# Attention's biases in two parts and another order of loads at its end, in a fused attention and feed-forward kernel

**Profiler page.** One profiled execution on the slowest core, in us unless ns is written; L12 is line 12 of the kernel. 1 busy time (PEld: TensorE's weight loads), 2 busy tenths in 40 slices (PEclk: granted clock), 3 DMA queues, 4 the chain that ended last, 5 costly groups with the idle time before them and its releaser, 6 DMA issues.

```text
span 1743.8 us, 23313 instructions; the slowest of 8 cores (1725.6 to 1743.8 us)
## 1 busy us (share of the span) xinstructions
PE 1644.6 (94%) x6672; PEld 1194.6 (69%) x6672; DVE 1207.9 (69%) x1428; ACT 1164.8 (67%) x2016; POOL 2.5 (0%) x7
## 2 busy tenths in 40 slices
PE   6998999998998997898999999999899999999996
PEld 2675555654654654577888888886678888888874
DVE  2677889889889895366655675586855675567467
ACT  1656879889888896375665566577675566556453
POOL 0000000000000000000000000000000000000000
PEclk9998999999999998999999999999999999999998
DMA  8545320003104135242533333272162333233112
GB/s 246 140 104 138 99 71 13 22 17 99 33 16 129 48 83 142 78 117 60 104 103 87 97 106 91 73 188 58 48 173 87 89 114 95 83 90 105 32 55 97
DMA packets 82661, 158.21 MB, mean 91 GB/s; under 512 B 19028, under 2 KB 27236, under 8 KB 82536
## 3 DMA queue, kind: packets, MB, share of 16 engines
q1 hardware_dynamic: 80232, 152.53, 31.9%
q10 hardware_dynamic: 2304, 4.20, 0.8%
HBM read 131.36 MB, written 16.88 MB: 85 GB/s over the span
## 4 chain that ended last, share of the span: by engine, by line
PE 79%; DVE 6%; ACT 5%; issue 4%; DMA 3%; SPq 1%; ACTq 0%; DVEq 0%
PE psHa L872 12%; PE psHb L872 12%; PE psOb L888 11%; PE psOa L888 11%; PE psSb L750 3%; PE psSa L750 3%; PE psUb L762 3%; PE psUa L762 3%; PE psUa L763 3%; PE psUb L763 3%; PE psYb L805 2%; PE psYa L801 2%; DVE eB L1127 1%; ACT xr L1470 1%; DMA w1f<-w1p 1%
## 5 line engine op out<-in xcount | busy, mean ns | idle before, releaser
L1127 DVE SCALAR_TENSOR_TENSOR eB<-eA,xr 128x1024 fp32r<-128x1024 f32 x256 | 311.1, 1223 | 39.7 <-ACT eA L1474 20.0
L872 PE MATMUL psHb<-zt,w1m 128*128 128x512 f32 x1024 | 245.4, 397 | 7.0 <-DVE w1m L1114 4.2
L872 PE MATMUL psHa<-zt,w1m 128*128 128x512 f32 x1024 | 245.2, 396 | 2.7 <-DVE r L1245 1.8
L1176 DVE SCALAR_TENSOR_TENSOR ht<-ht,hf 128x1024 fp32r<-128x1024 f32 x64 | 78.4, 1225 | 235.0 <-ACT ht L1544 235.0
L872 PEld LDWEIGHTS psHb<-zt,w1m 128*128 128x128 f32 x1024 | 193.4, 189 | 54.7 <-issue 9.0
L872 PEld LDWEIGHTS psHa<-zt,w1m 128*128 128x128 f32 x1024 | 193.5, 189 | 49.9 <-issue 4.2
L1514 ACT ACTIVATE hf<-evb,z1cols 128x128 f32<-128x128 f32 x500 | 158.5, 388 | 20.7 <-DVE ht L1176 20.7
L1447 ACT ACTIVATE w1t<-evb,z1cols 128x128 f32<-128x128 f32 x512 | 163.0, 390 | 12.6 <-DVE w1f L1110 12.4
L1470 ACT ACTIVATE xr<-psSa,Ub 128x1024 f32<-128x1024 f32 x128 | 143.5, 1121 | 37.2 <-PE psSa L750 35.4
L888 PE MATMUL psOa<-ht,w2A 128*128 128x512 f32 x480 | 152.4, 399 | 5.2 <-DVE r L1188 5.2
L1470 ACT ACTIVATE xr<-psSb,Ub 128x1024 f32<-128x1024 f32 x128 | 143.4, 1120 | 19.8 <-PE psSb L750 14.0
(11 more groups left out here) (213 smaller groups left out, 2667.1 us busy)
## 6 DMA issues: line engine op xcount, KB each, us to landing
w1f<-w1p SPq DMA_DIRECT2D x64, 512.0 KB, 4.2
w2f<-w2p SPq DMA_DIRECT2D x128, 256.0 KB, 2.7
wqs<-wq SPq DMA_DIRECT2D x16, 512.0 KB, 8.8
xf<-xT SPq DMA_DIRECT2D x16, 512.0 KB, 5.5
wos<-woT SPq DMA_DIRECT2D x16, 512.0 KB, 3.8
xqb<-xT SPq DMA_DIRECT2D x32, 256.0 KB, 4.8
z1d<-xqb SPq DMA_DIRECT2D x32, 256.0 KB, 4.8
zt<-z1d SPq DMA_DIRECT2D x16, 512.0 KB, 6.2
```

What stands on the lines that cost most here:

```text
L872: mm = e.matmul(half_(h_bank(k), half), w, half_(z_(c, second), half), start=(c == 0 and second == 0), stop=(c == DC - 1 and second == 1))
L1127: e.scalar_tensor_tensor(eB[:, ss], eA[:, ss], -(CS - 1.0), xr[:, ss], op0=ALU.mult, op1=ALU.add).then_inc(v_eb)
L1176: e.scalar_tensor_tensor(h_(n % 8, 1), h_(n % 8, 0), -(CS - 1.0), hf[:], op0=ALU.mult, op1=ALU.add).then_inc(v_h)
```

**Starting point.**

| what | value |
|---|---|
| time, median of 3 (lowest) | 1747.53 us (1741.3 us) |
| the profiled execution: time / span of its slowest core | 1745.35 us / 1743.8 us |
| spans of its eight cores | 1725.6 to 1743.8 us |
| mean granted TensorE clock of its cores | 0.983 to 0.988 |
| TensorE matmuls busy | 1644.6 us (94%) |
| VectorE busy | 1207.9 us (69%) |
| ScalarE busy | 1164.8 us (67%) |
| chain that ended last, by engine | PE 79%, DVE 6%, ACT 5%, issue 4%, DMA 3% |
| weight-tile loads `w1f<-w1p`, median from issue to landing | 4.2 us |

**Computes.**

```python
def layernorm(x):                      # no gain, eps = 1e-5, over the last axis
    m = mean(x); v = var(x)
    return (x - m) / sqrt(v + 1e-5)

def attn(x):                           # 8 heads of 256, latent of 64 shared by k and v
    q = (x @ Wq.T).reshape(b, t, 8, 256)
    kv = x @ Wkv_down.T
    k = (kv @ Wk_up.T).reshape(b, t, 8, 256)
    v = (kv @ Wv_up.T).reshape(b, t, 8, 256)
    a = softmax(einsum('bqhd,bkhd->bhqk', q, k) / 16)
    return einsum('bhqk,bkhd->bqhd', a, v).reshape(b, t, 2048) @ Wo.T

def ffn(x):                            # hidden width 4096
    lt = x[:, 1:17]; even, odd = lt[:, ::2], lt[:, 1::2]
    m1 = (even[:, :4, :, None] * odd[:, :4, None, :]).reshape(b, 4096, 1024)
    m2 = (even[:, 4:, :, None] * odd[:, 4:, None, :]).reshape(b, 1024, 4096)
    h = gelu(x @ W1.T + scale * einsum('bsd,bhd->bsh', x, m1) + b1)
    return h @ W2.T + scale * einsum('bsh,boh->bso', h, m2) + b2

x = layernorm(x + attn(x))             # x: (8, 2048, 1024) float32
x = layernorm(x + ffn(x))
```

**Patch.** Start of attention: the biases of tiles 0 to 11 (blocks 0 to 2) are computed while tiles 13 to 15 run; those of tiles 12 to 15 are computed in attention's first steps. The first scores wait for tiles 0 to 13 only, and each block's scores for the moves of that block only. Buffers that live at the start of attention are placed elsewhere. End of attention: the second W1 tile is split ahead of the last column tile of `zt`; the load of the last `zt` tile, of W1 tiles 2 and 3 go ahead of the residual rows `xqb` of the last block and of the store before them; the residual adds stand in another order around the fold of W1 tile 4.

```diff
@@ SBUF: A1, A2, wkvA, wkvB, kvf, sqk, xf, xA now ahead of sqp, qpm, kpm, kmx, ..., q2st, xB
@@ sync_program
+        e.wait_ge(v_ub, 4)
         load_xqb(0, 0)
         load_xqb(0, 1)
...
                 if r == 60:
                     store_z1(NQB - 2, 0)
-                if r == 62:
-                    load_xqb(NQB - 1, 0)
-                    store_z1(NQB - 2, 1)
         load_z(0, DC - 1)
+        load_w1(2)
         move_u(NQB * H - 1)
-        load_w1(2)
         spread_r(4 * NQB - 1)
+        load_w1(3)
+        load_xqb(NQB - 1, 0)
+        store_z1(NQB - 2, 1)
         load_xqb(NQB - 1, 1)
...
-                if k + 3 < NTB * HCN:
+                if 0 < k < NTB * HCN - 3:
                     load_w1(k + 3)
@@ tensor_program
+        def spread_bias(part, bank, n0, n1):
+            e.wait_ge(v_u, 2 * part + 2)
+            if part == 0:
+                e.wait_ge(v_vt, 4)
+            idb = idn[:]
+            for par in range(2):
+                row = bass.AP(tensor=idb.tensor, offset=idb.offset + par, ap=[[128, 2], [0, 128]])
+                mm = e.matmul(bank[:, par * 16 + n0:par * 16 + n1], row, qpm[:, n0:n1], start=True, stop=True)
+            mm.then_inc(pe_ub)
...
                 if n > 0:
                     q_norm(n - 1)
+                if n == 15:
+                    spread_bias(0, P[5], 0, 12)
...
-        q_norm(15)
-        e.wait_ge(v_u, 2)
-        e.wait_ge(v_vt, 4)
-        idb = idn[:]
-        for par in range(2):
-            row = bass.AP(tensor=idb.tensor, offset=idb.offset + par, ap=[[128, 2], [0, 128]])
-            mm = e.matmul(P[5][:, par * 16:(par + 1) * 16], row, qpm[:], start=True, stop=True)
-        mm.then_inc(pe_ub)
@@ scores(u)
             if u == 0:
                 e.wait_ge(v_kB, 8)
+                e.wait_ge(a_qq, 42)
+                e.wait_ge(v_q2, 28)
+            if u == 1:
                 e.wait_ge(a_qq, 48)
-                e.wait_ge(v_km, 1)
+                e.wait_ge(v_q2, 32)
+            if u % 64 == 0:
                 for p in range(4):
-                    e.wait_ge(s_q2[p], 128)
-                e.wait_ge(v_ub, 2)
+                    e.wait_ge(s_q2[p], 32 * (qi + 1))
...
         scores(0)
+        q_norm(15)
         scores(1)
...
+            if u == 3:
+                spread_bias(1, P[6], 12, 16)
@@ vector_program
+        def half_sums(part, n0, n1):
+            q = qpm[:, n0:n1]
+            e.tensor_scalar(q, q, kmx[:, 0:1], 0.5, op0=ALU.add, op1=ALU.mult).then_inc(v_u)
+            e.wait_ge(v_u, 2 * part + 1)
+            e.tensor_scalar_min(q, q, U_CLAMP).then_inc(v_u)
+        def bias_evict(part, bank, n0, n1):
+            b3 = bank[:, 0:32].rearrange("p (a n) -> p a n", n=16)[:, :, n0:n1]
+            e.wait_ge(pe_ub, part + 1)
+            e.tensor_scalar_mul(Ub[:].rearrange("p (a n) -> p a n", n=16)[:, :, n0:n1], b3, -1.0).then_inc(v_ub)
+            e.tensor_scalar(Ubc[:].rearrange("p (a n) -> p a n", n=16)[:, :, n0:n1], b3, -1.0, -LN_CS,
+                            op0=ALU.mult, op1=ALU.add).then_inc(v_ub)
...
+                if n == 15:
+                    bias_evict(0, P[5], 0, 12)
                 q_second(n)
...
+                    if tb == NQB - 1:
+                        e.wait_ge(v_nm, 17)
+                        e.reduce_max(kmx[:], kpm[:], axis=AX.X).then_inc(v_km)
+                        e.wait_ge(v_km, 1)
+                        half_sums(0, 0, 12)
-        q_max(15)
-        (reduce_max of kmx, the two operations on qpm, Ub and Ubc for all 16 tiles)
@@ vector_program, steps of attention
+            if u == 1:
+                q_max(15)
+                e.wait_ge(v_nm, 20)
+                half_sums(1, 12, 16)
+            if u == 4:
+                bias_evict(1, P[6], 12, 16)
...
         split_w1(0)
-        split_z(0, DC - 1)
         fold_w1(1, 0)
         fold_w1(1, 1)
         recip(4 * NQB - 1)
         split_w1(1)
+        split_z(0, DC - 1)
@@ vector_program, F1 tiles
-                if k + 3 < NTB * HCN and not split_late(k):
+                if k + 3 < NTB * HCN and not split_late(k) and k != 1:
                     fold_w1(k + 3, 0)
...
                 if k == 1:
                     residual(NQB - 1, 2)
+                    residual(NQB - 1, 3)
+                    fold_w1(4, 0)
+                    residual(NQB - 1, 4)
...
-                    for d in range(3, DC):
+                    for d in range(5, DC):
                         residual(NQB - 1, d)
@@ scalar_program
+            if u == 64 * (NQB - 1):
+                e.wait_ge(v_ub, 4)
...
         split_w1(0)
-        split_z(0, DC - 1)
         outer_w1(1, 0)
         evict_u(NQB * H - 1)
         outer_w1(1, 1)
         split_w1(1)
+        split_z(0, DC - 1)
```

More of the change, by code:

```diff
@@ L242, in build_nc @@
     QS = sb(es_kv, "QS", [128, H * T], F32R, "right")
+    A1 = sb(es_p, "A1", [128, DC * 512], F32R, "right")
+    A2 = sb(es_p, "A2", [128, DC * 512], F32R, "right")
+    wkvA = sb(es_p, "wkvA", [128, DC * 128], F32R, "right")
+    wkvB = sb(es_p, "wkvB", [128, DC * 128], F32R, "right")
+    kvf = sb(es_p, "kvf", [64, 512], F32, "right")
+    sqk = sb(es_p, "sqk", [128, 512], F32R, "right")
+    xf = sb(es_p, "xf", [128, 3 * 1024], F32, "right")
+    xA = sb(es_p, "xA", [128, 2 * DC * 512], F32R, "right")
+    sqp = sb(es_p, "sqp", [128, 512], F32R, "right")
     qpm = sb(es_p, "qpm", [2, 16], F32, "right")
@@ L250, in build_nc @@
     q2st = sb(es_p, "q2st", [128, 4 * 512], F32R, "right")
-    A1 = sb(es_p, "A1", [128, DC * 512], F32R, "right")
-    A2 = sb(es_p, "A2", [128, DC * 512], F32R, "right")
-    xA = sb(es_p, "xA", [128, 2 * DC * 512], F32R, "right")
     xB = sb(es_p, "xB", [128, 2 * DC * 512], F32R, "right")
[L255 to L260, removed]
     P = [ps(es_p, f"P{'abcdefgh'[i]}", [128, 512]) for i in range(8)]
```

**Effect.** The edit saved 0.62% of the run time.

The changed kernel took 1734.09 us (median of 8 runs), the kernel before in the same rounds 1744.74 us. The ratio is 0.9938, with a 95% interval of 0.9916 to 0.9961: 10.65 us faster, within 2%. The forecast had counted from a median of 1747.53 us, so 2.8 us of the distance to its 1731 us had gone with the base.

A forecast was written before the change was run, and what follows sets the result against it. TensorE was taken as the limit over most of the span (94% busy), except at two seams of attention. The terms 5 + 4 + 6.5 + 1.5 = 17 us off 1747.5 gave a forecast of 1731 us, range 1723 to 1741 us.

The forecast's parts named there:

- The third idle stretch: Last output projection: TensorE idles 6.61 us while VectorE waits 7.34 us for W1 tile 3; loading it ahead saves 6.5 us.
- The start of attention: Start of attention: first steps start some 6 us sooner, about 1 us returns inside the steps; counted as 5 us.
- the last query tile's second part: Start of attention: the last `q2st`, ending at 137.48 us, still stands ahead of `eA` on VectorE and of scores step 1.
- The second W1 tile: End of attention: earlier last `zt` load and second W1 tile split first remove a 4.17 us TensorE cost; counted as 4 us.
- The output projection: Last output projection: W1 tile 3 loaded ahead is there in time, 6.5 us, and a shorter idle keeps the clock up, 1.5 us.
- its 8: Last output projection: the 6.5 us for W1 tile 3's wait and the 1.5 us for the clock, taken together.
- the way to the other side: End of attention: residual rows or W1 tile 4 land some 20 us later, TensorE idles longer at the lower clock: 1754 us.
- The forecast's 1.5 us: Last output projection: the matmul behind the idle takes 0.77 us against just under 0.40; shorter idle keeps the clock up.
- the third gap: Last output projection: TensorE's 6.61 us idle, while VectorE's wait for W1 tile 3 holds back the first residual add.

**Why the prediction was right, and where its sum went wrong.**

The direction and the range held: 1731 us was forecast with a range of 1723 to 1741 us, and 1734.09 us was measured, 10.65 us under the kernel before where 16.5 us had been forecast. That the time came within 3.1 us of the forecast is in part luck: the base was 2.8 us lower than the one that the forecast counted from, and 1.9 us of the gain came in a stretch that it had no term for. The main cause of the gain is that two idle stretches of TensorE went away: one ahead of the first attention scores, 4.3 us net, and one ahead of the second W1 tile, 4.8 us. The third idle stretch, which the forecast had counted in full, came back in the same place under another name.

**The start of attention, forecast 5 us, measured 4.3 us.** The forecast said that the first steps would start some 6 us sooner, held only by the last query tile's second part, and that about 1 us would come back in the steps. The first scores came 7.1 us sooner in the mean of the eight cores and attention took 2.8 us longer: both parts were larger than forecast, and the two misses nearly cancel. With the start's change alone it was the same (133.1 us to the first scores and 532.0 us of attention, against 139.9 and 529.3), so the 2.8 us are its own. The lead was 6.6 us at the first step and 4.5 us from the thirteenth on: the second scores wait for the last query tile, the exponential behind them idled 1.93 us, and the last tile's norm and bias work now stands ahead of the third step on VectorE. How the 2.8 us divide between these was not tried.

**The second W1 tile, forecast 4 us, measured 4.8 us.** The forecast was that the early load of the last `zt` tile and the earlier split would remove a wait of TensorE. The distance between the first two W1 tiles' matmuls fell by 3.2 us, and the second tile's own matmuls from 9.0 to 7.4 us, because TensorE came to them without idle time at full clock (over these matmuls on the slowest cores the granted clock was 0.83 before and 1.00 after). The earlier load is enough for all of it: with the loads as changed but the split's order put back, the distance was 8.7 and 8.4 us on the two cores that can be read, against 8.8 in the changed kernel and 12.0 before. The order of the splits did nothing once the load was early. The load is not the only way, though: with the residual rows and the store put back ahead of the `zt` tile the distance was 10.4 us and the second tile's matmuls stayed at 7.4 us, so that with the second W1 tile split first a late `zt` tile cost 1.5 us of the 4.8 us.

**The output projection, forecast 6.5 us and 1.5 us of clock, measured 0.0 us.** This is the step that failed. The forecast took the wait for W1 tile 3 as the one thing between the engines and a projection without gaps, and said of the loads moved back only that the residual rows would come before TensorE had its first product. They did: in the profile of the changed kernel VectorE waits for no residual row at this place. But the forecast did not follow what stood behind them in the same queue. The store of the block before now stands among these loads, and the queue stops until it has landed (6.79 us in the chain of waits); behind it come the second half of the rows, four loads of even rows and W1 tile 4. In the mean of the cores the queue came to tile 4 6.2 us after its buffer was free, and the load then took 7.7 us to land; with the store and the rows' first half back in their old place it was 0.1 us and 5.2 us. The change had moved VectorE's fold of tile 4 from ahead of the third residual add to ahead of the fifth, which was not far enough: on the slowest core VectorE waited 9.49 us for the tile and TensorE 8.00 us, more than the 6.61 us of before. Three kernels show it, each by taking one piece of that chain away. The projection, 21.9 us in the mean both before and after, took 15.7 us with all residual adds ahead of tile 4's fold, 17.3 us with tile 4 loaded ahead of the rows' second half, and 15.1 us with the first half of the rows and the store back in their old place. So the gain that the forecast counted was real, up to 6.9 us (21.9 less 15.1) of its 8, and the change spent it again. The forecast did name this, tile 4 last in the queue, as the way to the other side, but as a landing some 20 us later that would bring the time to 1754 us, and put nothing of it into the sum.

The Trainium skill, in "DMA: Bandwidth & Descriptors", section "Two DMAs through the same engine are not ordered", says that the issuing engine has to wait for the first DMA's semaphore before it issues one that depends on it. The kernel does so between the store and the next load of the rows; the trace agrees, and shows that this holds the whole queue: on the slowest core it issued nothing for 5.7 us. For tile 4 the price of it is less, 3.3 us, since the tile's buffer came free only in the course of this wait.

**The clock.** The forecast's 1.5 us stood for matmuls at the lower clock behind the third gap. In the kernel after, the granted clock was 1.00 while the projection ran, 0.65 in the stretch of the 8.00 us gap and 0.67 in the 6 us behind it; the matmuls there took 0.63 us in place of 0.39. These are the levels of 1.2 and 2.4 GHz, each for a part of the stretch. In the kernel with the rows back in their place it stayed at 1.00 over the same stretches. The Trainium skill, in "TensorE: Matmul & The Clock Gate", section "Part 1: The HAM clock gate", says that the clock is gated to half when the engine has been idle; the trace agrees. The saving was real, but fell at the second W1 tile (1.6 us), and in the projection the new gap took it.

**What stays open.** The rest of the kernel, whose program was not changed but for one load's place, took 1022.0 us after and 1023.9 us before, and 1022.7 to 1025.0 us in the other profiles that can be read. The traces show where most of this lies. TensorE has one more gap ahead of its first matmuls with W2, of 1.0 to 6.5 us by core: in the mean 3.8 us before, 2.6 us in the changed kernel, 3.5 us with all residual adds first and 3.8 us with the rows back in their place. Over the 60 us around it (740 to 800 us) the mean granted clock was 0.966, 0.985, 0.966 and 0.963 in the same order. Against the changed kernel, gap and clock come, by my estimate, to some 2.0 us (0.9 us of gap, and 60 us at a clock lower by 0.019) of the 2.7 us by which the rest grew with the residual adds first. Whether the edits lengthen that gap, or its spread over the cores is chance, was not tried.

The projection lost 6.3 us with the residual adds first, but the mean span lost only 3.0 us against the changed kernel, and the ratio intervals to before (0.9832 to 0.9927, and 0.9916 to 0.9961) overlap. One pair can be compared in the same rounds: with the split's order alone put back, which keeps the long projection, the four lowest times, of 8, were 1732.96 to 1734.56 us; with the rows and the store back in their place the four lowest, of 10, were 1727.56 to 1729.78 us. There the shorter projection did reach the end of the kernel.

**The two parts together.** The end's part alone brought 0.6 us in the mean span, since its projection took 24.5 us; the start's part alone 4.6 us; both 10.9 us. Their sum is not the whole, and the difference is mostly the length of the new wait (2.5 us longer when the end stands alone) and the rest of the kernel (3.8 us).

**What to carry to other kernels.**

When a load moves ahead in a queue, price what it moves ahead of: follow every load behind it to its first reader, and give most care to a store whose landing the queue waits for, since all that follows inherits the wait. A wait that ends an idle gap is worth its length only if the next input in the same engine's program order is already there; look at the reader after the one that you free. An order of two operations, of two splits here, is worth nothing once both inputs are early. A queue's delay counts only from the moment at which the load's buffer is free.

**What the runs showed of the hardware that I had not expected.**

The same load of 512 KB landed in 3.6 us in the median of the changed kernel and in 10.29 us where it was last behind residual rows and even rows. Stretches of the slowest core of the kernel after (us; busy time of each engine; PEclk is the granted clock; then the DMA engines' busy share and GB/s):

```profile
675.00:693.00 18.00, 18.00 (x79) 14.41 (x77) 10.49 (x13) 11.45 (x20) 0.00 (x0) 1.00 0.79 193
693.00:702.00 9.00, 1.00 (x4) 0.64 (x3) 1.29 (x2) 1.36 (x5) 0.00 (x0) 0.65 0.76 222
702.00:708.00 6.00, 6.00 (x20) 4.73 (x19) 2.51 (x4) 0.96 (x2) 0.00 (x0) 0.67 0.01 3
```

The DMA engines were busy 79% and 76% of the time at 193 and 222 GB/s, so that tile 4 probably shared them with what was issued just before. In core 6 of the kernel with the rows put back they were busy 85% from 675 to 693 us, and 1% from 693 to 702 us: the store and the rows' first half had gone ahead, and tile 4 was in over 9 us sooner. The four loads of even rows, 128 KB each, spread over all partitions, took 9.5 us in the median at this place, longer than W1's 512 KB tiles (8.3 us): the size of a load said little of its time.
